# A message pass that reads its target digits from DRAM and sums channel by node

**Profiler page.** One profiled execution on the slowest core, in us unless ns is written; L12 is line 12 of the kernel. 1 busy time (PEld: TensorE's weight loads), 2 busy tenths in 40 slices (PEclk: granted clock), 3 DMA queues, 4 the chain that ended last, 5 costly groups with the idle time before them and its releaser, 6 DMA issues. The chain is left out here.

```text
span 11068.1 us, 140803 instructions
## 1 busy us (share of the span) xinstructions
PE 6909.0 (62%) x32264; PEld 6079.3 (55%) x32264; DVE 4662.5 (42%) x12446; ACT 3723.5 (34%) x7463; POOL 6547.0 (59%) x6482
## 2 busy tenths in 40 slices
PE   4788888889855555555565555555556555555555
PEld 2277777777744444544565445544546554554445
DVE  5744444444443333333343333333333333333334
ACT  2622222222213333333332333333332333333332
POOL 0166666666626666666645666666663666666662
PEclk8555555555556666666555665666665566556665
DMA  6111111111111111111112111111111111111111
GB/s 115 36 35 35 35 35 36 35 35 35 35 18 34 34 34 35 34 34 34 34 23 37 34 34 34 34 35 34 35 34 26 34 35 35 34 35 35 34 34 24
DMA packets 338291, 393.33 MB, mean 36 GB/s; under 512 B 225462, under 2 KB 232542, under 8 KB 336054
## 3 DMA queue, kind: packets, MB, share of 16 engines
q0 software_dynamic: 206976, 330.75, 15.6%
q1 hardware_dynamic: 131270, 62.12, 3.1%
HBM read 366.44 MB, written 25.99 MB: 35 GB/s over the span
## 5 line engine op out<-in xcount | busy, mean ns | idle before, releaser
L724 POOL DMA_INDIRECT rows<-table_a,idx x4851 | 4797.9, 989 | 2656.8 <-issue 1549.6
L1279 PE MATMUL ps<-rows,work 128*128 x9744 | 1897.4, 370 | 1724.9 <-ACT work L1211 1302.5
L1279 PEld LDWEIGHTS ps<-rows,work 128*128 128x128 f32 x9744 | 1758.9, 278 | 1936.4 <-issue 1934.3
L724 POOL DMA_INDIRECT rows<-table_m,idx x1617 | 1696.9, 1049 | 1334.6 <-issue 551.6
L1262 PE MATMUL ps<-ident,work 128*128 128x128 f32 x4872 | 1185.9, 419 | 1651.9 <-issue 1372.3
L1262 PEld LDWEIGHTS ps<-ident,work 128*128 128x128 f32 x4872 | 935.4, 220 | 1766.6 <-issue 1634.4
L1155 DVE SCALAR_TENSOR_TENSOR work<-dstf,big,select 128x224 f32 x696 | 314.6, 452 | 3018.8 <-issue 2271.8
L1218 ACT ACTIVATE work<-work,small 128x896 f32<-128x896 f32 x696 | 723.3, 1039 | 2440.9 <-issue 1770.9
L1144 DVE CUSTOM_DVE_ANT_0 work<-work,ps 128x896 f32<-128x896 f32 x696 | 757.0, 1088 | 1275.4 <-issue 947.0
L1270 PE MATMUL ps<-ident,work 128*128 128x128 f32 x4872 | 1103.8, 398 | 91.3 <-DVE work L1165 57.3
L1270 PEld LDWEIGHTS ps<-ident,work 128*128 128x128 f32 x4872 | 992.3, 219 | 95.9 <-DVE work L1165 59.5
(11 more groups left out here) (245 smaller groups left out, 7124.4 us busy)
## 6 DMA issues: line engine op xcount, KB each, us to landing
rows<-table_a,idx POOLq DMA_INDIRECT x4851
rows<-table_m,idx POOLq DMA_INDIRECT x1617
edge_parts<-big SPq DMA_DIRECT2D x6, 1617.0 KB, 7.8
big<-edge_parts SPq DMA_DIRECT2D x231, 42.0 KB
work<-edge_parts SPq DMA_DIRECT2D x50, 192.0 KB
table_a<-work SPq DMA_DIRECT2D x3, 2474.5 KB, 23.2
b_dram<-big SPq DMA_DIRECT2D x3, 1176.0 KB, 8.0
big<-b_dram SPq DMA_DIRECT2D x3, 1176.0 KB, 19.6
```

What stands on the lines that cost most here:

```text
L724: pool.indirect_dma_start(rows[:, k % RING, j, 0:width], None, table, bass.IndirectOffsetOnAxis(ap=idx[:, k // CHUNK, at:at + 1], axis=0)) ...
L1279: last = pe.matmul(ps[:, 6 + par, 0:D + 1], probT[:, par, j, :], rows_of(at("slot", 3))[:, j, 0:D + 1], start=(j == 0), stop=(j == TPG - 1))
```

**Timings so far.**

| what | value |
|---|---|
| median time | 11087.1 us |
| the profiled execution: its time, its span | 11069.92 us, 11068.1 us |
| message steps | from about 470 us to about 3108 us of the span |
| from the last message step to the first operation of attention | about 3108 to 3187 us |
| granted TensorE clock, 1384 to 2000 us | 0.53 of full speed |
| busy in the same 616 us: TensorE, VectorE, ScalarE, GpSimd | 541.07, 290.94, 141.55, 408.54 us |
| steps in 1000 to 2400 us | 126, that is 11.1 us a step |
| `inside` (reduce) and `b_win` in that stretch, mean of one | 375 ns, 306 ns |

**Task.**

```python
def _mlp(h, W, b, gamma, beta):
    h = jax.nn.relu(h @ W + b)
    mu = jnp.mean(h, axis=0)
    var = jnp.mean(jnp.square(h - mu), axis=0)
    return gamma * (h - mu) * jax.lax.rsqrt(var + EPS) + beta
node_feat = _mlp(x, W_node, b_node, g_node, beta_node)
edge_feat = _mlp(edge_attr, W_edge, b_edge, g_edge, beta_edge)
message = jnp.concatenate([x[row], x[col], edge_feat], axis=1)
message = _mlp(message, W_msg, b_msg, g_msg, beta_msg)
agg = jax.ops.segment_sum(message, col, num_segments=N)
x = _layernorm(x + agg + node_feat)
...  # three attention layers over the same edges, residual, layer norm
```

**Modification.** The target indices are split in setup into a high part and a low part of 7 bits, both exact in bf16, and stored as two more rows of the edge table in DRAM. In a step TensorE multiplies these rows by a constant (`pick`) and so lays each edge's target on every partition of PSUM; VectorE compares that with the node of each partition and writes the turned match directly (`eqT`). The transposes and ScalarE's copy go. `match` compares 32 columns in place of 4 times 32. `node_sums` has its operands exchanged: result channel by node (97x32) in place of node by channel (128x97), and it is added to the running sums in one operation. A gather of group g waits for the node sums of step g-2; before, a gather went on once the one before it had landed and its slot was free. The norm of the node features goes to the stage ahead, the last part of the layer is done by blocks of four tiles on three engines, and the wait for the gathered rows moves from `match` to `add_source`.

```diff
@@ pacing of the gathers (attention: a_sems["t_ready"], lead 1, as before)
-                        if not with_edges and not (isinstance(g, int) and g <= LEAD):
-                            pool.wait_ge(a_sems["t_ready"], g - LEAD)
+                        if not (isinstance(g, int) and g <= emit.lead):
+                            pool.wait_ge(emit.steps_told, g - emit.lead)   # message: s_ready, lead 1
...
-                            if with_edges and j == 0 and not (isinstance(g, int) and g == 0):
-                                settle((k - 1) % RING, 2 * c + (k - 1) // RING, TPG)
@@ accumulate
-                    dve.scalar_tensor_tensor(low, ps[:, 6 + par, 0:MW], withins[...], low, ALU.mult, ALU.add)
-                    dve.scalar_tensor_tensor(high, ps[:, 6 + par, 0:MW], withins[...], high, ALU.mult, ALU.add)
+                    sums = big[0:MW, bass.ds(at("node", 2), WA)]
+                    dve.tensor_tensor(sums, sums, ps[0:MW, 6 + par, 0:WA], ALU.add).then_inc(shared["done"], 1)
@@ match (VectorE)
-                    wait_positive(dve, shared["landed"], at("ready", 0), dve_wanted)
-                    for h in range(H):
-                        last = dve.scalar_tensor_tensor(eq[:, par, :, h * WA:(h + 1) * WA], ...)
+                    dve.scalar_tensor_tensor(eq[:, par], ...).then_inc(s["eq_ready"], 1)
...
+                    dve.wait_ge(s["dst_ready"], q + 1)
+                    if not (isinstance(q, int) and q < 2):
+                        dve.wait_ge(s["pre_ready"], 2 * q - 2)
+                    dve.tensor_scalar(eqT[:, par].rearrange("p (b n) -> p b n", b=2), ps[0:3 * WA, 0:2, 0:GE // 2],
+                                      base_w[...], selects[...],
+                                      ALU.subtract, ALU.is_equal).then_inc(s["eqt_ready"], 1)
@@ add_source
+                    wait_positive(dve, shared["landed"], at("ready", 1), dve_wanted)
@@ ScalarE: copy_match is taken out
@@ TensorE: turn_match is taken out
                 def edge_product(q, par, at):
-                    wait_positive(pe, shared["landed"], at("ready", 0), pe_wanted)
+                    wait_positive(pe, shared["edged"], at("ready", 0), pe_wanted)
                     if not (isinstance(q, int) and q == 0):
                         pe.wait_ge(s["ut_ready"], q)
-                    for half in range(2): ...   # We_b
+                        pe.wait_ge(s["eqt_ready"], q)
+                    for at_bank, weights, told in ((0, pick[:], "dst_ready"), (2, wt["We_b"][:], "u_ready")):
+                        for half in range(2):
+                            last = pe.matmul(bank(at_bank + half, D, GE // 2), weights, edge_ring[...], start=True, stop=True)
+                        last.then_inc(s[told], 1)
@@ node_sums
-                        last = pe.matmul(ps[:, 6 + par, 0:MW], eq[:, par, j, :], rr[:, par, j, :], ...)
+                        last = pe.matmul(ps[0:MW, 6 + par, 0:WA], rr[:, par, j, :], eq[:, par, j, :], ...)
```

More of the change, by code:

```diff
@@ L32 @@
 LAG = 4
-LEAD = 1
+LEAD_M = 1
 WA = 32
@@ L44 @@
 ROW_B = D
-TBW = WA + 4
+TBW = WA + 5
 PARTS = [(0, 0), (1, 0), (2, 0), (0, 1), (1, 1), (0, 2)]
 KE = len(PARTS) * DE
+KD = KE + 2
+DIGIT = 7
 QUADS_A = [[("row", -4), ("row", -3), ("row", -2), ("row", -1)],
@@ L58 @@
            [("slot", -3), ("slot", -2), None, None]]
[L59 to L62, removed]
+QUADS_M = [[("ready", -1), ("ready", 0), ("ready", 1), ("slot", -1)],
+           [("slot", 0), ("window", 0), ("window", 1), ("shift", 0)],
+           [("shift", 1), ("parts", 0), ("parts", 1), ("table", 0)],
+           [("table", 1), ("node", -2), ("node", -1), None],
            [("ready", 0), ("ready", 1), ("eslot", 0), ("eslot", 1)]]
@@ L160, in gnn_kernel @@
         W3s = sb("W3s", [D + 1, D])
+        pick = sb("pick", [KD, D], BF16)
+        node_fix = sb("node_fix", [D + 1, D])
+        sum_fix = sb("sum_fix", [D + 1, D])
         LOADS = 13 + 2 * H
@@ L183, in gnn_kernel @@
         s_parts = sem("s_parts")
+        s_dst = sem("s_dst")
+        s_digit = sem("s_digit")
+        DSEG = EPAD // P
+        dst_c, dst_d = (rows[:].rearrange("p r j c -> p (r j c)")[:, k * DSEG:(k + 1) * DSEG].bitcast(I32) for k in range(2))
+        digits = [big[:, k * (DSEG + 1) // 2:(k + 1) * (DSEG + 1) // 2].bitcast(BF16)[:, 0:DSEG] for k in range(2)]
         def edge_view(v):
@@ L217, in _ @@
                                          v[:, h, :].rearrange("l (c o) -> c l o", o=1)).then_inc(s_load, 16)
+                for k in range(2):
+                    sp.wait_ge(s_digit, 2 * k + 2)
+                    sp.dma_start(edge_parts[KE + k:KE + k + 1, :].rearrange("c (p n) -> (c p) n", p=P), digits[k]).then_inc(s_parts, 16)
                 for e in range(3):
@@ L264, in _ @@
                 dve.scalar_tensor_tensor(select[:, :, 0:WA], select[:, :, 0:WA], float(WA), n_of, ALU.mult, ALU.add)
-                dve.tensor_scalar(within[:, :, 1], away, 0.0, None, ALU.is_le).then_inc(s_const, 1)
+                dve.tensor_scalar(select[:, :, WA + 4], select[:, :, WA + 4], small[:, 1:2], None, ALU.add)
+                dve.tensor_scalar(pick[:], ones[0:KD, 0:D], small[0:KD, 2:3], None, ALU.mult).then_inc(s_const, 1)
                 dve.wait_ge(s_const, 5)
-                dve.scalar_tensor_tensor(within[:, :, 0], away, float(-WA), within[:, :, 1], ALU.is_gt, ALU.mult).then_inc(s_const, 1)
-                dve.wait_ge(s_const, 6)
-                dve.tensor_scalar(within[:, :, 1], away, float(P - WA), None, ALU.is_gt).then_inc(s_const, 1)
+                dve.wait_ge(s_dst, 16)
+                for k, (of_digit, by, op) in enumerate(zip(digits, (DIGIT, (1 << DIGIT) - 1), (ALU.arith_shift_right, ALU.bitwise_and))):
+                    if k:
+                        dve.wait_ge(s_digit, 2)
+                    dve.tensor_scalar(dst_d, dst_c, by, None, op).then_inc(s_digit, 1)
+                    dve.wait_ge(s_digit, 2 * k + 1)
+                    dve.tensor_copy(of_digit, dst_d).then_inc(s_digit, 1)
                 dve.wait_ge(s_load, LOADED)
                 dve.tensor_copy(dstf[:, TPG:], work[:, 0:NG * TPG].bitcast(I32)).then_inc(s_const, 1)
-                dve.wait_ge(s_const, 8)
+                dve.wait_ge(s_const, 6)
                 split(dve, s_split, e_all, e_part)
                 we, spare = wt["We6"][:], work[0:KE, 2048:2048 + D]
-                n = 8
+                n = 6
                 for v in (1, 2):
@@ L298, in gnn_kernel @@
         got_i = work[:, 6144 + LISTW:6144 + 2 * LISTW].bitcast(I32)
-        FIELDS = ("q", "group", "base", "ready", "slot", "eslot", "row", "table", "window", "parts", "tile", "within")
+        FIELDS = ("q", "group", "base", "ready", "slot", "eslot", "row", "table", "window", "parts", "shift", "node")
         of = {f: work[:, 5120 + 8 * k:5120 + 8 * k + STEPS_AT] for k, f in enumerate(FIELDS)}
-        INTS = ("group", "ring", "base", "window", "table", "tile", "within")
+        INTS = ("group", "ring", "base", "window", "table")
         int_of = {f: work[:, 5632 + 8 * k:5632 + 8 * k + STEPS_AT].bitcast(I32) for k, f in enumerate(INTS)}
@@ L418, in _ @@
                     dve.tensor_scalar(int_of["window"], int_of["base"], 5, None, ALU.arith_shift_right)
[L419 to L423, removed]
+                    link(dve.tensor_scalar(int_of["table"], int_of["base"], WA - 1, None, ALU.bitwise_and))
+                    for f, of_int in (("window", "window"), ("table", "table"), ("shift", "table")):
+                        dve.tensor_copy(of[f], int_of[of_int])
+                    dve.tensor_copy(of["node"], of["base"])
                     link(dve.tensor_copy(of["slot"], int_of["ring"]))
@@ L541, in gnn_kernel @@
         s_sq = sem("s_sq")
+        s_nodes = sem("s_nodes")
+        lift_n = sb("lift_n", [D, D + 1])
         with nc.Block() as block:
@@ L612, in _ @@
             def _(dve):
+                for b in range(NB):
+                    m = min(512, N - b * 512)
+                    last = dve.bn_stats(lnst[0:D, b, :], nfT[:, b * 512:b * 512 + m])
+                last.then_inc(s_nodes, 1)
+                dve.wait_ge(s_nodes, 1)
+                dve.bn_aggr(small[0:D, 42:44], lnst[0:D, 0:NB, :].rearrange("p n s -> p (n s)")).then_inc(s_nodes, 1)
+                dve.wait_ge(s_nodes, 2)
+                dve.tensor_scalar(small[0:D, 43:44], small[0:D, 43:44], EPS, None, ALU.add).then_inc(s_nodes, 1)
+                dve.wait_ge(s_nodes, 4)
+                dve.reciprocal(small[0:D, 43:44], small[0:D, 43:44]).then_inc(s_nodes, 1)
+                dve.wait_ge(s_nodes, 5)
+                dve.tensor_tensor(small[0:D, 43:44], small[0:D, 43:44], cols[:, 1:2], ALU.mult).then_inc(s_nodes, 1)
+                dve.wait_ge(s_nodes, 6)
+                dve.tensor_tensor(small[0:D, 42:43], small[0:D, 42:43], small[0:D, 43:44], ALU.mult).then_inc(s_nodes, 1)
+                dve.tensor_scalar(lift_n[:, 0:D], ident[0:D, 0:D], small[0:D, 43:44], None, ALU.mult).then_inc(s_nodes, 1)
```

(156 more changed lines are left out.)

169 lines of the change are left out of this document (53 added, 116 removed).

**Outcome.** The edit cost 1.7% of the run time.

The changed kernel takes 11274.8 us (median of 8 executions, 11266.9 to 11287.9), the kernel before 11082.5 us beside it (8 executions, 11063.99 to 11111.59): a ratio of 1.0172, 95% interval 1.0158 to 1.0185. It is slower by 1.7%, some 192 us.

The account below looks back on a forecast made before the run. TensorE and VectorE taking turns bound the message pass: a 12.1 us step, 1.0 us more in each of 232 steps, +230 us, less about 30 at the layer's end, plus some 10 of setup: 11,300 us, range 11,000 to 11,480.

Parts of the forecast that it names:

- The round, part by part: Message pass: TensorE and VectorE take turns, 12.0 us and some tenths; counted as 12.1, 1.0 us more in each of 232 steps.
- The message product: TensorE's part of the round from its first weight load to the edge product, put at 4.4 us.
- the digit product: The second product the change adds on TensorE, put at 0.98 us, 1.0 in the round.
- The node sums: TensorE's part of the round, expected to shorten from 3.29 us to 2.1 us.
- The rule given for it: Node sums scaled by weight columns and moving columns, 97 and 32 for 128 and 97: about 129/225 of 3.29, say 2.1 us.
- The compare of the turned match: VectorE's compare of 896 PSUM columns in the round, about 1.05 us by the slope of the two additions.
- The reduce and the window rows: VectorE's part of the round after the compare, put at 0.7 us.
- Steps at the higher clock take some off: Message pass: some steps at a higher clock shorten the round; the step is counted as 12.1 us.
- The gathers stay off the path: Message pass: 7 held gathers of about 1.25 us have a step and more to land, so add nothing.
- The end of the layer: Last part of the layer, now in blocks, gives back about 30 us.
- the start: Setup ahead of the message pass, expected to cost some 10 us.
- The strongest way to the other side: Hold removes the 2.15 us stall in every second step; clock near full, round 10.2 us, about 10,850 us; faster 0.23.

**Why the prediction was right.**

The forecast was 11,300 us, from a round in which TensorE and VectorE wait for each other; measured was 11,274.8. The main cause, shown: with the changed order of work TensorE and VectorE take turns in every step of the message pass, 12.26 us a round, where the kernel before took 11.22 us a step with TensorE busy for 88% of the time. The turned match, which ScalarE used to copy off the path, is now made by VectorE behind a product that TensorE issues only after the message product of the step before. With nothing changed but VectorE's 0.85 us addition of squares, put behind the operations that the node sums wait for (`add_source`), the kernel took 11093.3 us in place of 11274.8, and a step 11.48 us. With `add_source` put ahead of the match, undisturbed steps took 8.37 us.

- The round, part by part, was forecast at 12.0 us and some tenths and measured at 12.26. The message product was put at 4.4 us and takes 4.42, the digit product at 1.0 and takes 1.24 with its hand-over.
- The node sums were put at 2.1 us and take 2.24 from their start to the message product's. The rule given for it does not hold: 129/225 of 3.29 us, by the columns loaded and moved, is 1.9 and was written as 2.1. The operations themselves take 2.49 us, 0.76 of the 3.29 before and not 0.57. That the term came out close is luck.
- The compare of the turned match was put at 1.05 us by the slope of the two additions; it takes 1.21 us, 1.13 of them ahead of the next operation. The Trainium skill, "VectorE: DVE Perf Modes", section "The TRN2 errata — SBUF-src ops pay a fixed extra latency per instruction", gives a formula for reads from PSUM by which 896 columns would take an estimated 1.06 us, its factor Accel taken as 1. The trace has 1.206 us, and the measurement decides.
- The reduce and the window rows cost 0.52 us for the 0.7 forecast, the squares 0.77 for 0.85, the additions 0.94 for 1.0, because consecutive operations overlap by 0.07 to 0.08 us; the ReLU costs 1.00 for 0.86 with its hand-over to TensorE.
- "Steps at the higher clock take some off" did not happen: the clock was 0.50 through the whole pass, so the step is 12.24 us and not 12.1. The kernel before was at 0.53 and its step over the whole pass 11.22, not the 11.1 of its middle, since its start has a pause of some 40 us. The two slips cancel by luck: +236 us measured for +230 forecast.
- The lower clock is not the main cause: with the squares moved, 181 of the 192 us came back at the same 0.50. It has a share in the 1.02 us a step all the same. The mean matmul of the message product went from 452 to 466 ns; on the 7.9 us that TensorE has in the round this makes some 0.24 us, and by the ratio of 0.53 to 0.50 it would be 0.45 (both estimates). No run separates that share.
- The gathers stay off the path, as forecast: the additions that need the rows have 0.0 us of idle time ahead of them, and with the hold loosened, so that a gather of group g waits for the node sums of step g-7 in place of g-2, a step stayed at 12.25 us.
- The end of the layer gives back 44 us for the 30 forecast, and the start costs 13.5 us for the 10.
- The strongest way to the other side was that the stalls ahead of the node sums came from gathers that ran freely, that a hold would end them, and that a clock near full would give a round of 10.2 us and 10,850 us in all. Its 10.2 us are not worked out: with TensorE's 7.5 us halved at the 2.4 GHz level its own terms give some 8.3 us (estimate). The clock stayed at 0.50. In the kernel before, a hold to the node sums of step g-4 made it 0.5% slower and left its stalls. Late starts, where an operation begins long after the product that it reads had ended by the trace, did go in the changed kernel: ScalarE's ReLU of the edge part starts within 0.13 us of the recorded end of its product in all 232 steps, where 46 of the 232 starts before came more than 2 us behind. But with the hold of the changed kernel loosened to step g-7 there are none either, so it was not the tight hold that ended them. A round longer than the 8.75 us of a group's gathers leaves GpSimd pauses of its own; that this is what ended them is argued, not shown.

What stays open: why the kernel with `add_source` first averages 11.29 us a step and not about 9, the 8.75 us that seven gathers take to issue being the nearest limit. Between its short steps VectorE and ScalarE start 9 us and more after the products they read had ended by the trace. A loosened hold did not help (11096.8 us), one more pause of GpSimd in each group did (10887.2 us). That gathers without a pause delay what TensorE hands on fits all three, but the path of the delay is argued, not shown.

**What to carry to other kernels.**

When a piece of work moves from an engine beside the path to one that also serves the path, write down one whole step of both engines in their program order and look for a loop. Here TensorE got less work (busy for 8.4 us of a step in place of 9.7), and the step still grew by a microsecond, because it had become the sum of a turn of TensorE and a turn of VectorE. An in-order engine should do first what another engine waits for; moving one operation behind the one that is waited for gave back 1.6% with no work saved. And a gain that is promised by a shorter round is only paid out as far as the next limit, so look at single steps as well as at the mean.

**What the runs showed of the hardware.**

While GpSimd issued indirect gathers back to back (one each 1.25 us, 0.30 us between them), operations of VectorE and ScalarE that wait for TensorE alone could start late: 15.5 and 21.9 us after the operation before them in the run with loosened gathers, where the matmuls took 2.02 us by the trace, and 9 us late in the run with `add_source` first. Not each of them did: in the first of these runs six additions from 482 to 491 us followed each other with 1.15 us of idle time between them, and gathers were issued from 483 us on. In the changed kernel, whose GpSimd paused about 2.7 us in each step, none of ScalarE's 232 starts of that kind was more than 0.13 us late, and its executions lay within 0.2% of each other (11266.9 to 11287.9 us).

The granted clock stayed at 0.50, the 1.2 GHz level, through the whole pass after the change, in which TensorE stood still for 3.9 us ahead of the node sums of every step. It was 0.53 in the mean before, where such a stall of more than 1 us stood ahead of 104 of the 232 node sums.
